# Causal triangles added on TensorE, an earlier first readout and a wider key schedule in a transformer block on eight cores

### Which function is being tuned?

```python
x = x + attn(layernorm(x))          # below
x = x + ffn(layernorm(x))           # W1, round and clip, gelu, W2

def attn(x):
    q = rmsnorm((x @ wq).reshape(b, s, 16, 128))         # rope on 64 of 128
    latent = x @ w_kv_down
    v = latent @ wv
    k = rmsnorm(concat([rope(latent @ w_k_rope), latent @ w_k_nope]))
    scores = einsum('bhqd,bhkd->bhqk', q, k) / sqrt(128)
    scores = where(tril(ones((s, s), bool)), scores, finfo.min)
    return (softmax(scores) @ v).reshape(b, s, 2048) @ wo
```

### Which lines change?

VectorE's triangle products, their semaphore and the 0/1 tile go away. In their place TensorE adds a tile `negm` (0 on and below the diagonal, -30000 above it) to each diagonal block of 128x128 scores, by a matmul of the identity with `negm` into the same PSUM tile. The readout of a unit is split: its first bank (queries 0 to 255 of the 512) is read two steps ahead of the second, before the unit's last pair has been multiplied. Key tiles 8 to 63 start at other steps (10, then 9.5 steps apart, the last at step 536 in place of 503), their sums one step later, and rope two steps behind the norm; their transposes come 15 or 17 steps behind their start, the last at step 553. The loads of wo move from step 522 to step 557.

```diff
-DIAG_UPTO = [sum(1 for q in range(p + 1) if diag_of(2 * q) >= 0) for p in range(NPAIR)]
+MASKED = -30000.0
...
+    if i < 12:
+        return 17 + 8 * (i - 8)
     if i < 16:
-        return 16 + 8 * (i - 8)
-    return 80 + 9 * (i - 16)
+        return 50 + 10 * (i - 12)
+    return 90 + 19 * (i - 16) // 2
...
-RED_AT = {k_at(i, 3, 6, 7): i for i in range(64)}
+RED_AT = {k_at(i, 3, 6, 8): i for i in range(64)}
 NORM_AT = {k_at(i, 6, 9, 11): i for i in range(64)}
+ROPE_AT = {k_at(i, 6, 9, 13): i for i in range(64)}
...
 def k_tr(i):
-    return k_at(i, 8, 12, 15, 16)
+    return k_at(i, 8, 13, 15 if i < 12 else 17)
...
-            g.affine_select(tri, tri, pattern=[[1, 128]], compare_op=OP.is_ge, fill=0.0,
+            g.affine_select(negm, negm, pattern=[[1, 128]], compare_op=OP.is_ge, fill=MASKED,
                             base=0, channel_multiplier=-1).then_inc(s_cst, 1)
...
-                if it == 522:
+                if it == 557:
...
-            def av_out(u):
-
-                b = [bank[out_bank(2 * u)], bank[out_bank(2 * u + 1)]]
-                if u >= 2:
+            def av_out(u, p):
+
+                b = bank[out_bank(2 * u + p)]
+                if p == 0 and u >= 2:
                     v.wait_ge(s_T, TIDX[1, u - 2] + 1)
-                else:
+                elif p == 0:
                     v.wait_ge(s_qT, 64)
-                v.wait_ge(s_av, UNIT_END[u] + 1)
-                for p in range(2):
-                    v.reciprocal(rl[:, 2 * p:2 * p + 2], view(b[p], 128, [[129, 2]]))
+
+                v.wait_ge(s_av, UNIT_END[u] + (1 if p == 1 else -1))
+                v.reciprocal(rl[:, 2 * p:2 * p + 2], view(b, 128, [[129, 2]]))
                 v.drain()
...
-            def mask(p):
-
-                c0 = COL0[p]
-                tiles = view(pt[p % 3], c0, [[640, 2], [1, 128]])
-                v.wait_ge(s_exp, p + 1)
-                v.tensor_tensor(tiles, tiles, view(tri, 0, [[0, 2], [1, 128]]), OP.mult
-                                ).then_inc(s_msk, 1)
...
-                p = (it - 3) // 2
-                if it % 2 == 1 and 0 <= p < NPAIR and diag_of(2 * p) >= 0:
-                    mask(p)
+                if it - 3 in UNIT_END:
+                    av_out(unit_of(it - 3), 0)
                 if it - 5 in UNIT_END:
-                    av_out(unit_of(it - 5))
+                    av_out(unit_of(it - 5), 1)
...
+                    j = diag_of(n)
                     mm = t.matmul(bank[n % 4][:, c0:512], kT[g % 2][:, hh, kt * 128:(kt + 1) * 128],
                                   qT[:, 4 * g + hh, qb * 512 + c0:(qb + 1) * 512],
-                                  start=True, stop=True)
+                                  start=True, stop=(j < 0))
+                    if j >= 0:
+
+                        mm = t.matmul(bank[n % 4][:, 128 * j:128 * j + 128], ident, negm,
+                                      start=False, stop=True)
...
-                if j >= 0:
-                    t.wait_ge(s_msk, DIAG_UPTO[p])
-                else:
-                    t.wait_ge(s_exp, p + 1)
+                t.wait_ge(s_exp, p + 1)
```

More of the change, by code:

```diff
@@ L80, in kb_of, with k_at @@
         return 2 + 6 * (i - 6)
+    if i < 12:
+        return 17 + 8 * (i - 8)
     if i < 16:
-        return 16 + 8 * (i - 8)
-    return 80 + 9 * (i - 16)
[L86 to L92, removed]
+        return 50 + 10 * (i - 12)
+    return 90 + 19 * (i - 16) // 2
+def k_at(i, first, second, third):
+    return kb_of(i) + (first if i < 6 else second if i < 8 else third)
 KB = {kb_of(i): i for i in range(64)}
@@ L227, in build_nc @@
     ident = sb("ident", [128], BF16, MISC)
-    tri = sb("tri", [128], BF16, MISC + 256)
+    negm = sb("negm", [128], BF16, MISC + 256)
     ck = sb("ck", [16, 16], F32, MISC + 512)
@@ L354, in build_nc @@
         s_exp = sem("s_exp")
-        s_msk = sem("s_msk")
         s_av = sem("s_av")
@@ L455, in gpsimd_prog @@
             g.memset(ident, 1.0)
-            g.memset(tri, 1.0).then_inc(s_fill, 1)
+            g.memset(negm, 0.0).then_inc(s_fill, 1)
             g.wait_ge(s_fill, 1)
@@ L648, in key_part @@
                                     view(krs[i % 2], 0, [[1, 4], [0, 128]]), OP.mult)
+                if it in ROPE_AT:
+                    i = ROPE_AT[it]
                     v.drain()
@@ L698, in vector_prog @@
                         key_steps(its_of(n)[2:4])
-            def av_out(u):
-                b = [bank[out_bank(2 * u)], bank[out_bank(2 * u + 1)]]
-                if u >= 2:
+            def av_out(u, p):
+                b = bank[out_bank(2 * u + p)]
+                if p == 0 and u >= 2:
                     v.wait_ge(s_T, TIDX[1, u - 2] + 1)
-                else:
+                elif p == 0:
                     v.wait_ge(s_qT, 64)
-                v.wait_ge(s_av, UNIT_END[u] + 1)
-                for p in range(2):
-                    v.reciprocal(rl[:, 2 * p:2 * p + 2], view(b[p], 128, [[129, 2]]))
+                v.wait_ge(s_av, UNIT_END[u] + (1 if p == 1 else -1))
+                v.reciprocal(rl[:, 2 * p:2 * p + 2], view(b, 128, [[129, 2]]))
                 v.drain()
[L711 to L715, removed]
-            def mask(p):
-                c0 = COL0[p]
-                tiles = view(pt[p % 3], c0, [[640, 2], [1, 128]])
-                v.wait_ge(s_exp, p + 1)
-                v.tensor_tensor(tiles, tiles, view(tri, 0, [[0, 2], [1, 128]]), OP.mult
-                                ).then_inc(s_msk, 1)
+                v.tensor_tensor(avt[u % 2][:, 2 * p:2 * p + 2, :],
+                                view(b, 0, [[129, 2], [1, 128]]),
+                                view(rl, 2 * p, [[1, 2], [0, 128]]), OP.mult
+                                ).then_inc(s_avE, 1)
             for it in range(0, NIT):
```

### What does the profiler show before the change?

How to read it: one execution, slowest core, us unless ns; L and a number is a source line. 1 busy time by engine, 2 the same in 40 slices (tenths; PEclk the granted TensorE clock), 3 DMA queues, 4 the chain that set the end, 5 groups by cost and what they waited for, 6 DMA issues and landing times.

```text
span 2911.4 us, 42103 instructions; the slowest of 8 cores (2893.2 to 2911.4 us)
## 1 busy us (share of the span) xinstructions
PE 2743.8 (94%) x14817; PEld 1345.4 (46%) x15104; DVE 1003.7 (34%) x2342; ACT 712.0 (24%) x1320; POOL 228.1 (8%) x369
## 2 busy tenths in 40 slices
PE   4999978787889999999999999999999999999999
PEld 2544445454555444444444444444444444444444
DVE  5635666767653444332001332001332001333000
ACT  4633346666674112111000111000111000111000
POOL 0000234344410000000000000000000000000000
PEclk9999989999999999999999999999999999999999
DMA  8698888999994334444655445555445565445562
GB/s 197 152 116 117 102 102 102 110 110 111 110 159 131 145 145 173 153 153 166 196 189 177 153 154 166 182 195 181 152 152 167 181 195 182 154 153 168 181 193 97
DMA packets 109833, 445.40 MB, mean 153 GB/s; under 512 B 13632, under 2 KB 13888, under 8 KB 101440
## 3 DMA queue, kind: packets, MB, share of 16 engines
q1 hardware_dynamic: 90000, 335.65, 34.6%
q0 software_dynamic: 9984, 90.19, 25.3%
q10 hardware_dynamic: 9648, 16.85, 2.0%
HBM read 499.25 MB, written 100.66 MB: 206 GB/s over the span
## 4 chain that ended last, share of the span: by engine, by line
PE 86%; DVE 4%; issue 3%; ACT 3%; DMA 2%; DVEq 2%; POOL 1%; ACTq 0%; SPq 0%; POOLq 0%
PE b L1181 15%; PE b L1209 15%; PE s L1181 15%; PE s L1209 15%; PE s L1134 8%; PE s L961 7%; PE b L1105 2%; ACT pt L893 2%; PE s L1075 2%; PE s L947 2%; DMA xa<-x 2%; PE b L1008 2%; PE b L997 1%; POOL krs L504 1%; DVE rt L526 1%
## 5 line engine op out<-in xcount | busy, mean ns | idle before, releaser
L910 ACT ACTIVATE act<-t 128x512 bf16<-128x512 f32 x256 | 161.0, 629 | 1383.3 <-DVE t L778 1383.3
L1209 PE MATMUL b<-wr,act 128*128 128x512 bf16 x2007 | 441.2, 379 | 2.2
L1209 PE MATMUL s<-wr,act 128*128 128x512 bf16 x2005 | 440.9, 379 | 2.3
L1181 PE MATMUL b<-qT,wr 128*128 128x512 bf16 x2008 | 440.2, 379 | 2.1
L1181 PE MATMUL s<-qT,wr 128*128 128x512 bf16 x1945 | 426.5, 379 | 2.1
L893 ACT ACTIVATE pt<-s,nb 128x1024 bf16<-128x1024 f32 x320 | 318.1, 1027 | 148.2 <-PE s L1075 146.9
L1209 PEld LDWEIGHTS b<-wr,act 128*128 128x128 bf16 x2048 | 200.4, 98 | 241.6
L1209 PEld LDWEIGHTS s<-wr,act 128*128 128x128 bf16 x2048 | 200.4, 98 | 241.6
L1181 PEld LDWEIGHTS b<-qT,wr 128*128 128x128 bf16 x2048 | 200.4, 98 | 241.6
L1181 PEld LDWEIGHTS s<-qT,wr 128*128 128x128 bf16 x1984 | 194.1, 98 | 233.9
L1105 PE MATMUL b<-v,pt 128*128 128x129 bf16 x2176 | 190.1, 223 | 60.3 <-DVE avt L712 32.8
(11 more groups left out here) (126 smaller groups left out, 1782.0 us busy)
## 6 DMA issues: line engine op xcount, KB each, us to landing
wr<-w2b SPq DMA_DIRECT2D x256, 512.0 KB, 3.8
wr<-w1b SPq DMA_DIRECT2D x252, 512.0 KB, 3.4
w1b<-w1p POOLq DMA_DIRECT2D x64, 512.0 KB, 27.5
w2b<-w2p POOLq DMA_DIRECT2D x64, 512.0 KB, 34.2
xa<-x SPq DMA_DIRECT2D x16, 1024.0 KB, 12.5
xd<-x SPq DMA_DIRECT2D x16, 1024.0 KB, 4.8
x2s<-xd SPq DMA_DIRECT2D x16, 1024.0 KB, 4.3
xr<-x2s SPq DMA_DIRECT2D x64, 256.0 KB, 3.8
```

The source lines that it names most:

```text
L910: s.activation(act[:, a_pos(fc), :], t2[fc % 2], AF.Gelu_apprx_tanh, scale=0.1).then_inc(s_gel, 1)
L1181: mm = t.matmul(bank[4 * (tb % 2) + fc % 4], wt[:, dc * 128:(dc + 1) * 128], qT[:, dc, tb * 512:(tb + 1) * 512], start=(dc == 0), stop=(dc ...
L1209: return t.matmul(bank[b0 + tcl], act[:, col, tcl * 128:(tcl + 1) * 128], wt[:, fs * 512:(fs + 1) * 512], start=(fc == 0), stop=(fc == 63))
```

### How long did it take before?

| what | value |
|---|---|
| median of 3 runs (lowest to highest) | 2902.8 us (2901.13 to 2904.1) |
| the profiled execution: own time, span of its slowest core | 2912.93 us, 2911.4 us |
| spans of the eight cores | 2893.2 to 2911.4 us |
| TensorE busy | 2743.8 us, 94% of the span |
| VectorE, ScalarE, GpSimd busy | 1003.7, 712.0, 228.1 us |
| chain that ended last | TensorE 86%, VectorE 4%, issue 3%, ScalarE 3%, DMA 2% |
| first and last instruction of the product with wo | 899.9 us, 1137.5 us |
| TensorE busy in 480 to 540 us (attention, with key tiles) | 46.94 of 60 us |
| TensorE, ScalarE busy in 840 to 900 us (attention, no key tiles) | 54.06, 56.98 of 60 us |

### Did it help?

Run time stayed within half a per cent, down by 0.36%.

| | before | changed |
|---|---|---|
| median of seven runs each | 2903.64 us | 2892.63 us |
| ratio (95% interval) | | 0.9964 (0.9951 to 0.9977) |
| profiled execution: own time, spans of the cores | 2912.93 us, 2893.2 to 2911.4 us | 2892.07 us, 2880.8 to 2890.5 us |
| mean of the eight cores: first score to first product with wo ("attention" from here on) | 517.8 us | 496.6 us |
| first to last instruction of the product with wo | 236.2 us | 246.2 us |

The change is faster by 11 us. Attention gave 21 us, and the product with wo took 10 us back. (The last landing is worked out: the start of the last of the four issues plus the longest time to landing.

What follows compares the result with a forecast made beforehand. In attention TensorE was taken to wait, in order, for VectorE. Triangles -12, readout -25, V copy and its like -5 and added matmuls +15 gave -27 us, so 2876 us, expected within 2856 to 2896 us.

Steps and rivals of the forecast that it cites:

- What attention gives back the end should get: Behind attention: nothing changes there, so the whole gain of attention, within the forecast -27 us, should reach the kernel's end.
- just fits, with a risk of a few us: Loads of wo, issued at step 557: landing within 52.7 us, wanted after about 44 us, the fourth 10 us later.
- The readout, put at 25 us: TensorE's wait for `avt` in attention: reading the first bank earlier removes three quarters of 32.8 us, 25 us.
- The V copy, put at 5 us less: TensorE's waits in attention for the V copy and its like: shrink by some 5 us as VectorE gets more room.
- The triangles, put at 12 us gained and 15 us paid: In attention: the 12.2 us wait on `pt` goes whole; 256 added matmuls at 0.058 us cost TensorE 15 us.
- The other side: Attention and wo: waits only move to other VectorE results, TensorE pays 15 us and a late wo; 2918 us, slower 0.10.

### Why the direction was right and the size wrong

**The main cause.** The kernel became 11 us faster (2903.64 to 2892.63 us), where 27 us were forecast. The gain comes from reading a unit's first bank out two steps earlier: with that alone in the kernel before, it took 2892.06 us against 2903.09 us, as much as with the whole change. The whole change without it took 2898.16 us, a gain that is not clear of noise (0.9993, 0.9966 to 1.002). The triangles, with the wider key steps, shorten attention by another 5 us (501.5 to 496.6 us), but the end sees nothing of it, because the loads of wo land when they did: a mean of 883.3 us with the readout alone and 884.4 us with the whole change. That wait for wo is what cut the gain most: with the key steps of before and the last eight conversions of weights moved behind wo it was gone, and the kernel took 2885.3 us.

**"What attention gives back the end should get": this step failed.** Attention shrank by 21.2 us, and the product with wo behind it grew from 236.2 to 246.2 us, mean of the eight cores. TensorE waited 2.9 to 14.6 us for wo, and on a core that waited 13.6 us it ran on at a granted clock of 0.50, the 1.2 GHz level, for the first microseconds after it. The prediction had put this at "just fits, with a risk of a few us". Two things were wrong in it.

- It took 52.7 us from issue to landing from one core, the slowest in attention. On the other seven cores of the kernel before the longest landing was 58.0 to 65.5 us, more than the 54 us that it had counted from the issue to the use of the fourth load.
- It let wo land a fixed time after its issue. Between 480 and 780 us the DMA engines' share is 1.00 on core 0, before and after, at 109 and 112 GB/s: they are full, nearly all of it with the conversions of w1 and w2 to bf16, and a faster attention hardly speeds those up: the last of them landed at 834.3 us before and 827.2 us after, 7 us earlier, while attention ended 23 us earlier. The last load of wo landed 56.5 us behind it before and 57.2 us after. With the key steps put back, wo was issued 16.4 us earlier and landed at the same 884.4 us. With the last eight conversions moved behind wo as well, it landed at 864.3 us, the product with wo was back at 236.4 us, and the kernel took 2885.3 us. The Trainium skill says in "DMA: Bandwidth & Descriptors", section "Queues, rings and completion order", of the queues of SyncE and ScalarE, that on each DMA engine descriptors are consumed in ring order. The conversions and the loads of wo go through GpSimd's queue, and the equal landing of loads issued 16.4 us apart, behind the same conversions, agrees with the same order there.

**The readout, put at 25 us: mis-sized.** The wait did go, 32.7 to 2.5 us. But a wait on one in-order engine for another was worth less than its row: with the readout split alone 31.9 us of its wait went, 18.2 us of waits came back at the V copy, the triangles and the finished units' copy, and attention shrank by 16.3 us. Put back alone in the changed kernel, it cost attention only 6.7 us. So the gains of the parts overlap; that this is because each shortens the same chain between TensorE and VectorE is likely but not shown.

**The V copy, put at 5 us less: the sign was wrong.** That wait rose from 13.0 to 22.9 us. With the readout split alone it rose as much, to 24.9 us, and with the readout put back alone it fell to 11.5 us, so the readout is behind it and neither the triangles nor the key steps. A reading that fits, but that no run tried: TensorE comes to the key transposes earlier, and VectorE's copy of V, which must leave PSUM bank 7 first, doesn't.

**The triangles, put at 12 us gained and 15 us paid.** The price of one matmul was right, 0.056 us from start to start. The net was not: with the triangles back on VectorE attention became 3.5 us longer, where the prediction made it 3 us shorter. The wait for them came back as 17.7 us, more than the 12.4 us of before, and TensorE's busy time in attention fell only from 425.1 to 418.9 us. A cost that the prediction did not have is that "issue" waits over 0.3 us halved with it, from 20.0 to 10.6 us (see "What stays open").

**The other side**, waits that only move and a late wo, came true by half: much of the removed waits moved and wo was late, and the rest of the gain was real. That attention's own 21 us came as near to the forecast 27 us as it did is in part luck, since the terms for the V copy and for the triangles were off in opposite directions.

**What stays open.** TensorE's idle time in attention fell from 92.4 to 70.2 us, which is what attention gained; its busy time stayed, 424.8 to 425.1 us (means of the cores), although 256 matmuls at 0.056 us came in. The granted clock, 0.97 before and 0.98 after in attention, is a part of that; the rest is not settled. The waits put down to "issue" can be read further than the view does. On the eight cores, in attention, the changed kernel has 106 of them over 0.3 us, 20.0 us a core, where the kernel before has 26 and 3.9 us. Every one of these 132 ends within 1.7 us after a 16 KB packet of instructions landed (the DMA queue that the page calls "instruction"), and only some 12% of TensorE's other waits do. One of them on core 0, where such a packet landed at 450.0 us:

```profile
451.46 0.39 PE L1097 MATMUL b<-v,pt 128*128 128x129 bf16 x4 [2.03 <-issue]
```

So there TensorE very likely waits for its own instructions, on DMA engines that are full. Part of what VectorE's waits gave went into these; no run tried to take them away.

### What carries over to other kernels?

When a stage gets shorter, list every load that must land before the next stage begins, and ask what sets its landing: on full DMA engines it was here the bytes ahead of it (wo landed some 57 us behind the last conversion in six kernels), and an earlier issue bought nothing (16.4 us earlier, the same landing), while moving bytes that nobody needs yet behind it did (20 us). Take such a landing time from all cores, not from the page's one. And don't price a wait between two in-order engines at its whole row before a run of that edit alone: here 31.9 us of waits were worth 16.3 us.

### What did the runs show of the hardware?

- The conversions of w1 and w2, from memory to memory, show a far lower rate than the loads of wo on engines that are as busy: 109 to 112 GB/s at a DMA share of 1.00 between 480 and 780 us on core 0, against 201 to 240 GB/s at 1.01 to 1.06 while wo is loaded (windows of both kernels, the last of the changed one). Both turn float32 into bf16, and the profile counts the 512 KB that one conversion writes, not the 1 MB that it reads; reading and writing together are, as an estimate, 3 x 109 to 3 x 112, some 330 GB/s.
- TensorE's instructions come by DMA too, in packets of 16 KB, some 36 of them in attention. On full DMA engines, 132 of 132 "issue" waits over 0.3 us in attention, before and after, ended within 1.7 us after such a packet landed.
- Two neighbouring cores seem to slow each other's loads. With the last conversion behind wo the four cores without a wait were one of each pair (0 and 1, 2 and 3, 4 and 5, 6 and 7). On core 5, in 40 slices of 810 to 900 us, the rate is about 210 GB/s until some 6 us after core 4's loads were issued at 822.1 us, and about 160 GB/s from there until wo has landed (each core's time counts from its own first instruction, so the two are not aligned exactly):

```profile
GB/s 0 7 100 208 213 218 217 211 173 147 166 158 155 138 162 171 178 167 160 162 180 171 180 228 342 89 184 93 211 100 191 91 206 55 120 96 149 135 76 215
```

  The Trainium skill's "HBM Reference", section "Specifications (TRN2)", says that the two cores of a pair share the bandwidth of their memory. This one execution agrees with that, and no run isolates it.
